# Nine places for the attention bias, stacked operands of six steps in turn, and the first FFN bias added on ScalarE

**Profile.** One profiled execution on the slowest core, in us unless ns is written; L12 is line 12 of the kernel. 1 busy time (PEld: TensorE's weight loads), 2 busy tenths in 40 slices (PEclk: granted clock), 3 DMA queues, 4 the chain that ended last, 5 costly groups with the idle time before them and its releaser, 6 DMA issues.

```text
span 400.7 us, 6706 instructions
## 1 busy us (share of the span) xinstructions
PE 355.0 (89%) x2202; PEld 209.4 (52%) x2202; DVE 288.4 (72%) x1022; ACT 229.6 (57%) x396; POOL 150.0 (37%) x156
## 2 busy tenths in 40 slices
PE   4725689999999999999889999998999999999566
PEld 2314266565656655566546446665566545556132
DVE  2551799879798687599757774999888687895132
ACT  3410265867768653956737457767677664768201
POOL 2205245545454342264434322625546333452010
PEclk9985689999999999999999999999999999999959
DMA  5889999999999840366999631788999654700000
GB/s 164 324 268 240 222 292 303 288 303 336 381 379 308 303 186 1 119 226 235 317 270 244 247 105 62 267 311 280 276 300 334 255 204 164 279 7 0 0 0 28
DMA packets 27571, 88.39 MB, mean 221 GB/s; under 512 B 5064, under 2 KB 15886, under 8 KB 19344
## 3 DMA queue, kind: packets, MB, share of 16 engines
q10 hardware_dynamic: 8936, 61.08, 44.2%
q1 hardware_dynamic: 18600, 26.86, 23.1%
HBM read 81.04 MB, written 6.82 MB: 219 GB/s over the span
## 4 chain that ended last, share of the span: by engine, by line
PE 73%; issue 12%; DVE 6%; DMA 4%; ACT 2%; POOL 1%; SPq 0%; POOLq 0%; ACTq 0%; DVEq 0%
PE ring L843 25%; PE ctx_acc L854 13%; PE score L833 13%; PE ring L745 4%; PE ring L796 3%; PE ring L715 2%; PE ring L701 2%; PE ring L695 2%; DMA k_stack<-scratch_k 2%; PE ring L807 2%; PE ring L753 2%; PE ring L708 1%; PE ring L744 1%; DMA scratch_k<-work 1%; PE ring L862 1%
## 5 line engine op out<-in xcount | busy, mean ns | idle before, releaser
L539 POOL TENSOR_TENSOR bias<-row_max,bias 128x512 f32<-128x512 f32 x128 | 132.3, 1049 | 173.9 <-DVE row_max L1153 173.3
L1153 DVE CUSTOM_DVE_ANT_0 bias<-score,bias 128x512 f32<-128x512 f32 x256 | 166.4, 685 | 20.2 <-issue 18.6
L631 ACT ACTIVATE probs<-ring 128x512 f32<-128x512 f32 x256 | 135.2, 602 | 56.9 <-PE ring L843 54.3
L843 PEld LDWEIGHTS ring<-const,bias 128*128 128x128 f32 x1024 | 114.7, 143 | 35.7 <-issue 25.7
L843 PE MATMUL ring<-const,bias 128*128 128x128 f32 x1024 | 129.2, 276 | 4.2 <-ACT bias L623 3.7
L833 PE MATMUL score<-k_stack,q_stack 73*128 73x512 bf16 x256 | 79.1, 388 | 7.9 <-DVE row_max L1153 7.0
L854 PE MATMUL ctx_acc<-probs,v 128*9 128x512 f32 x512 | 65.6, 594 | 0.0
L623 ACT ACTIVATE bias<-bias,row_max 128x512 f32<-128x512 f32 x64 | 46.0, 721 | 28.0 <-DVE row_max L1153 27.9
L833 PEld LDWEIGHTS score<-k_stack,q_stack 73*128 73x128 bf16 x256 | 28.0, 115 | 51.4 <-DVE row_max L1153 42.9
L1160 DVE TENSOR_SCALAR bias<-bias,row_max 128x512 f32<-128x512 f32 x64 | 46.1, 720 | 0.9
L496 POOL TENSOR_TENSOR rstd<-rstd,minus_half 128x4 f32<-128x4 f32 x10 | 10.3, 1028 | 48.6 <-DVE rstd L961 48.5
(11 more groups left out here) (106 smaller groups left out, 243.3 us busy)
## 6 DMA issues: line engine op xcount, KB each, us to landing
bias<-in_bias_dram ACTq DMA_DIRECT2D x58, 1024.0 KB, 7.7
bias<-in_bias_dram SPq DMA_DIRECT2D x6, 1024.0 KB, 10.1
scratch_q<-work SPq DMA_DIRECT2D x12, 384.0 KB, 3.9
q_stack<-scratch_q SPq DMA_DIRECT2D x16, 288.0 KB
k_stack<-scratch_k SPq DMA_DIRECT2D x48, 96.0 KB
scratch_k<-work SPq DMA_DIRECT2D x12, 128.0 KB, 4.1
w<-in_L_cond_W_dram SPq DMA_DIRECT2D x4, 256.0 KB, 31.5
x<-in_x_t_dram SPq DMA_DIRECT2D x2, 256.0 KB, 2.9
```

The source lines that it names most:

```text
L539: nc.gpsimd.tensor_tensor(tile, top.to_broadcast([P, S]), tile, ALU.subtract).then_inc(shift_pool, 1)
L631: nc.scalar.activation(probs_of(step, j, c), bank_of(("turn", n)), ACT.Exp, scale=-1.0).then_inc(probs_ready, 1)
L843: mm = nc.tensor.transpose(bank[:, t * P:(t + 1) * P], bias[:, head % BIAS_HEADS, t, c * P:(c + 1) * P], ident)
L1153: nc.vector.tensor_tensor_reduce(bias[:, slot, t, :], score[:, m % BANKS, :], bias[:, slot, t, :], 1.0, LOWEST, ALU.add, ALU.max, row_max[ ...
```

**Starting point.**

| what | value |
|---|---|
| median of 3 runs | 408.74 us (404.99 to 410.85) |
| the profiled execution's own time | 402.47 us |
| its span | 400.7 us |
| mean granted TensorE clock | 0.957 of full speed |
| TensorE products busy | 355.0 us (89%) |
| TensorE weight loads busy | 209.4 us (52%) |
| VectorE busy | 288.4 us (72%) |
| ScalarE busy | 229.6 us (57%) |
| GpSimd busy | 150.0 us (37%) |
| chain that ended last | PE 73%, issue 12%, DVE 6%, DMA 4%, ACT 2%, POOL 1% |

**Computes.**

```
def layer(src, mask, t, attention_bias, ...):        # run twice, with two sets of weights
    emb = silu(sin_emb(t)) @ W_ada + b_ada
    scale, shift = split(emb[:, None, :], 2)
    x = ln(src) * (1 + scale) + shift
    q, k, v = heads(x @ Wq + bq), heads(x @ Wk + bk), heads(x @ Wv + bv)   # 16 heads of 8
    scores = einsum('bhqd,bhkd->bhqk', q / sqrt(8), k) + attention_bias    # (2, 16, 512, 512), f32
    probs = softmax(where(mask, -inf, scores))
    x = x + einsum('bhqk,bhkd->bhqd', probs, v).reshape(B, S, D) @ Wo + bo
    h = ln(x) * g2 + beta2
    z = h @ W1 + b1                                                        # 512 hidden features
    return x + (z * sigmoid(1.702 * z)) @ W2 + b2

x = layer(x, ..., L0 weights)
x = ln(gelu(x @ Wi[e] + bi[e]) @ Wo[e] + bo[e] + x) * gamma[e] + beta[e]   # one expert for each batch
x = rotate(x, theta, phi)
x = layer(x, ..., L3 weights)
```

**Patch.**

- The bias has nine places, so a load is issued nine heads ahead. Three heads are loaded at the start, three between the first stacks, three after the parts of the second batch are stored.
- The stacks have six places, used in turn; a load of step 6 or later first waits until the scores of the step six before are done. The key mask's row is loaded with each step, and TensorE no longer waits for mask rows of all heads before its first row of the table.
- Each part of Q is stored once, not in three copies; the load repeats it. The scratch of K has another order of rows to match.
- The first FFN bias is a column for each chunk. ScalarE adds it (a pass from PSUM into SBUF); tanh and the gate's product read the SBUF tile. The TensorE product with the bias and GpSimd's split of the bias rows are gone, and the ring's bank is free after ScalarE's pass.
- The dense weights of layer L0 are loaded after the stacks of step 5, those of L3 after the expert's weights; each layer has its own semaphores.
- The order tables stay, but for one point less in GpSimd's. The tile `squares` takes the memory of `ctx_t`.

```diff
-BIAS_HEADS = 6
+BIAS_HEADS = 9
+STACKS = 6
...
-    "...pppppppp",
+    "..pppppppp",
...
-        q_stack = sb("q_stack", [KR, B * H, S], BF16)
-        k_stack = sb("k_stack", [KR, B * H, S], BF16)
+        q_stack = sb("q_stack", [KR, STACKS * G, S], BF16)
+        k_stack = sb("k_stack", [KR, STACKS * G, S], BF16)
+        key_mask = sb("key_mask", [2 * ROW, S], BF16)[:, :]
...
+        squares = ctx_t
...
-        scratch_q = [nc.dram_tensor(f"scratch_q{b}", (2, PARTS, PARTS, P, S), BF16, kind="Internal").ap() for b in range(B)]
-        scratch_k = [nc.dram_tensor(f"scratch_k{b}", (2, PARTS, P, S), BF16, kind="Internal").ap() for b in range(B)]
+        scratch_q = [nc.dram_tensor(f"scratch_q{b}", (2, PARTS, P, S), BF16, kind="Internal").ap() for b in range(B)]
+        scratch_k = [nc.dram_tensor(f"scratch_k{b}", (2, HD, PARTS, H, S), BF16, kind="Internal").ap() for b in range(B)]
...
-            "hid": lambda n: (act_ready, n + 1),
+            "hid": lambda n: (hid_based, n + 1),
...
                         if s == 0:
-                            sp.dma_start(scratch_q[b][l, p].rearrange("j r n -> r j n"),
-                                         qk_parts[:, p, 0:1, :].to_broadcast([P, PARTS, S])).then_inc(parts_out, 16)
+                            sp.dma_start(scratch_q[b][l, p], qk_parts[:, p, 0, :]).then_inc(parts_out, 16)
                         else:
-                            sp.dma_start(scratch_k[b][l, p], qk_parts[:, p, 1, :]).then_inc(parts_out, 16)
+                            sp.dma_start(scratch_k[b][l, :, p], qk_parts[:, p, 1, :]).then_inc(parts_out, 16)
 
             def load_stacks(step):
...
+                l, b, i = step // NI, step % NI // IB, step % STACKS
+                h0 = (step % IB) * G
                 heads = slice(i * G, (i + 1) * G)
-                src = scratch_q[b][l].rearrange("i j (d h) n -> (i j d) h n", h=H)
-                sp.dma_start(q_stack[0:KP, heads, :], src[:, h0:h0 + G, :]).then_inc(stacks_in[i], 16)
-                src = scratch_k[b][l].rearrange("j (d h) n -> (j d) h n", h=H)
+                if step >= STACKS:
+
+                    sp.wait_ge(scores_ready, TILES * (step - STACKS + 1))
+
+                src = scratch_q[b][l].rearrange("i (d h) n -> (i d) h n", h=H)[:, h0:h0 + G, :].unsqueeze(1)
+                sp.dma_start(q_stack[0:KP, heads, :], src.to_broadcast([PARTS * HD, PARTS, G, S])).then_inc(stacks_in[i], 16)
+                src = scratch_k[b][l].rearrange("d j h n -> (d j) h n")
                 for p in range(PARTS):
                     rows = slice(p * PARTS * HD, (p + 1) * PARTS * HD)
                     sp.dma_start(k_stack[rows, heads, :], src[:, h0:h0 + G, :]).then_inc(stacks_in[i], 16)
+                sp.dma_start(k_stack[KP:KR, heads, :],
+                             key_mask[ROW * b:ROW * b + 1, :].unsqueeze(1).to_broadcast([1, G, S])).then_inc(stacks_in[i], 16)
...
-            for head in range(BIAS_HEADS - 3):
+            for head in range(3):
                 first_bias(head)
-            for l, n in enumerate(LAYERS):
-                sp.dma_start(hid_row[l:l + 1, :], a[f"{n}_cond_b1"]).then_inc(hid_row_in, 16)
...
             store_parts(0)
             sp.wait_ge(key_step, 1)
-            for b in range(B):
-                sp.dma_start(k_stack[KP:KR, b * H:(b + 1) * H, :],
-                             key_mask[ROW * b:ROW * b + 1, :].unsqueeze(1).to_broadcast([1, H, S])).then_inc(key_rows_in, 16)
             sp.wait_ge(parts_out, 16 * 2 * PARTS)
             load_stacks(0)
             for n in range(3):
-                first_bias(BIAS_HEADS - 3 + n)
+                first_bias(3 + n)
                 load_stacks(1 + n)
             store_parts(1)
+            for head in range(6, BIAS_HEADS):
+                first_bias(head)
             sp.wait_ge(parts_out, 16 * 2 * PARTS * 2)
-            load_block(1)
...
+            load_stacks(4)
+            load_stacks(5)
+            dense_weights(0)
             for l, n in enumerate(LAYERS):
...
+                for c in range(FC):
+                    sp.dma_start(b1[:, l, c:c + 1], a[f"{n}_cond_b1"][0:1, c * P:(c + 1) * P].rearrange("a p -> p a")).then_inc(b1_in, 16)
+            load_stacks(6)
+            load_stacks(7)
             for b, e in enumerate(experts):
...
+            dense_weights(1)
+
             for k in range(B, BLOCKS):
                 store_parts(k)
                 sp.wait_ge(parts_out, 16 * 2 * PARTS * (k + 1))
-
-                sp.wait_ge(scores_ready, IB * TILES * (k - 1))
                 load_block(k)
...
+                        nc.scalar.activation(hidden[:, c, :], bank_of(("hid", n)), ACT.Identity, scale=1.0,
+                                             bias=b1[:, k // B, c:c + 1]).then_inc(hid_based, 1)
+                        act.wait_ge(hid_based, n + 1)
                         if c > 1:
                             act.wait_ge(act_ready, n - 1)
-                        nc.scalar.activation(gate[:, c % 2, :], bank_of(("hid", n)), ACT.Tanh, scale=0.851).then_inc(gate_ready, 1)
+                        nc.scalar.activation(gate[:, c % 2, :], hidden[:, c, :], ACT.Tanh, scale=0.851).then_inc(gate_ready, 1)
...
-                    pe.wait_ge(fill_done, 5)
-                    pe.wait_ge(hid_bias_in, 16 * 2)
-                    pe.wait_ge(ffn_w_in, 16 * 4)
-                nc.tensor.matmul(bank, hid_bias[:, l, c * P:(c + 1) * P], ones_bf[:, :], start=True, stop=False)
-                nc.tensor.matmul(bank, w1[:, l, c * P:(c + 1) * P], y[:, :], start=False, stop=True).then_inc(hid_ready, 1)
+                    pe.wait_ge(ffn_w_in[l], 16 * 2)
+                nc.tensor.matmul(bank, w1[:, l, c * P:(c + 1) * P], y[:, :], start=True, stop=True).then_inc(hid_ready, 1)
...
-            pe.wait_ge(key_rows_in, 16 * (1 + B))
             with pe.If(by_query > 0):
...
-                        nc.vector.scalar_tensor_tensor(hidden[:, c, :], gate[:, c % 2, :], 1.0, bank_of(("hid", n)),
+                        nc.vector.scalar_tensor_tensor(hidden[:, c, :], gate[:, c % 2, :], 1.0, hidden[:, c, :],
                                                        ALU.add, ALU.mult).then_inc(act_ready, 1)
```

More of the change, by code:

```diff
@@ L252, in build @@
         bv = sb("bv", [P, 2, D])
-        hid_split = sb("hid_split", [2, PARTS, F], BF16)
-        hid_bias = sb("hid_bias", [P, 2, F], BF16)
+        b1 = sb("b1", [P, 2, FC])
         minus_half = sb("minus_half", [P, QT])
@@ L288, in build @@
         wq, wk = (ctx_tok[:, 2 * n:2 * n + 2, :, :].rearrange("p l i n -> p l (i n)") for n in range(2))
-        ctx_t, y, centred, squares = (sb(n, [P, S]) for n in ("ctx_t", "y", "centred", "squares"))
+        ctx_t, y, centred = (sb(n, [P, S]) for n in ("ctx_t", "y", "centred"))
+        squares = ctx_t
         work = sb("work", [P, FC + 2, S])
@@ L293, in build @@
         qk_parts = work[:, 2:2 + PARTS, :].bitcast(BF16).rearrange("p i (s n) -> p i s n", s=2)
-        hid_row = ctx_raw[0:2, :]
         mask_u8 = probs[:, 0, 0:2, :].bitcast(U8).rearrange("p c (t s) -> p (c t) s", s=S)
-        key_mask = probs[0:2 * ROW, 3, 0, :].bitcast(BF16)[:, 0:S]
         key_rest = probs[0:2 * ROW, 3, 1, :]
@@ L316, in build @@
         qkv_in = [sem(f"qkv_in{l}") for l in range(2)]
-        attn_w_in, ffn_w_in, expert_in = map(sem, ("attn_w_in", "ffn_w_in", "expert_in"))
+        attn_w_in = [sem(f"attn_w_in{l}") for l in range(2)]
+        ffn_w_in = [sem(f"ffn_w_in{l}") for l in range(2)]
+        expert_in = sem("expert_in")
         bias_in = [sem(f"bias_in{n}") for n in range(BIAS_HEADS)]
         parts_out = sem("parts_out")
-        stacks_in = [sem(f"stacks_in{i}") for i in range(NI)]
-        key_rows_in, out_done, by_feature = map(sem, ("key_rows_in", "out_done", "by_feature"))
+        stacks_in = [sem(f"stacks_in{i}") for i in range(STACKS)]
+        ones_row_in, out_done, by_feature = map(sem, ("ones_row_in", "out_done", "by_feature"))
         fill_done, scal_f, ident_ready, ctx_clear, table_in = map(
@@ L329, in build @@
         rot_step, rot_made, rot_ready = map(sem, ("rot_step", "rot_made", "rot_ready"))
-        hid_row_in, hid_step, hid_bias_in = map(sem, ("hid_row_in", "hid_step", "hid_bias_in"))
+        b1_in, hid_based = map(sem, ("b1_in", "hid_based"))
         ln_centred, ln_squared, ln_scaled, ln_var, ln_vareps, ln_rstd, ln_spread, ln_normed, ln_out = map(
@@ L404, in store_parts @@
                         if s == 0:
-                            sp.dma_start(scratch_q[b][l, p].rearrange("j r n -> r j n"),
-                                         qk_parts[:, p, 0:1, :].to_broadcast([P, PARTS, S])).then_inc(parts_out, 16)
+                            sp.dma_start(scratch_q[b][l, p], qk_parts[:, p, 0, :]).then_inc(parts_out, 16)
                         else:
-                            sp.dma_start(scratch_k[b][l, p], qk_parts[:, p, 1, :]).then_inc(parts_out, 16)
```

(58 more changed lines are left out.)

**After the run.** The kernel now needs 0.89% more time.

The changed kernel takes 409.96 us (median of 12 executions, 405.09 to 412.85) against 408.5 us of the kernel before (403.69 to 410.85). The ratio is 1.0089, with an interval from 1.0052 to 1.0125: slower by nearly 1%, where 404 us were forecast. Executions of both kernels spread by about 2%, so one profile may lie some microseconds from another: the two profiles lie 7.1 us apart (spans 400.7 and 407.8 us), about twice the difference by the ratio (0.89% of 408.5 us is 3.6 us). They tell where time goes; the ratios tell how much.

A forecast was written before the change was run, and what follows sets the result against it. With TensorE busy almost without a gap, its own work and the waits at the start and between the layers set the end. 408.7 us less 2 (start), 1.5 (FFN) and 1 (between layers) gave about 404 us, range 397 to 411.

The forecast's parts named there:

- the stretch between the layers: Between the layers: Q's single copy leaves less ahead of K's store, perhaps 1.5 us; one more mask-row issue; 1 us taken.
- bias transfers called neutral: Bias loads: issued behind the same exponentials, transfers keep their times but for three heads; more places bring nothing by themselves.
- The start: Kernel start: without the mask-row wait TensorE enters the table up to 2.81 us sooner, less flags and branch; 2 us taken.
- The FFN: The four FFNs: 16 bias products leave TensorE (6.8 us), ScalarE takes on 16 passes; together a gain of 1.5 us.
- The rival named: ScalarE's FFN passes delay exponentials, about 2 us per FFN; mask row delays stacks; near 415 us; over 2% slower: 0.07.

**Why the prediction was wrong.**

**The main cause.** The scratch of K in DRAM got a new order of rows, so each store of K writes eight groups of 16 rows instead of 128 rows one after the other. That made the last store before the second layer slow, 6.4 us against 1.8 us when that order alone was taken back. So the store was still under way when the packets of a 1 MB bias load came. Three such loads were issued from 6.2 us before to 1.3 us after the first load of the second layer's stacks, and their queue took 72 to 82% of the engines' time in the stretches read, beside 7 to 23% for the queue of the stores and stacks. The first score of the second layer came 14.6 us after that first load was issued, and TensorE had stood without a product for 8.9 us. With only K's stores put back to 128 rows in a row (the rows of K are thereby mixed up, so this is a probe and no usable kernel) the kernel took 400.05 us, ratio 0.9899 (0.9819 to 0.9978) to the kernel before, instead of 1.0089 (1.0052 to 1.0125).

**The step that failed: the stretch between the layers.** The forecast took 1 us of gain there, from Q's single copy with less ahead of K's last store. The new order of K's rows stands in the diff, but the sum put it at nothing, without a reason. In the profiles the stretch lost 10.4 us: 2.0 in the store, 5.9 in the loads, 2.6 because TensorE's granted clock fell from 1.00 to 0.50 of full speed (from 2.4 to 1.2 GHz) while it idled, and the next products ran at half. What the forecast said of Q's single copy fits: with K's stores in rows one after the other, the time from K's last store to the first load was 1.8 us against 4.4 us before, a gain of 2.6 us where 1.5 us was supposed.

**The second failure: bias transfers called neutral.** The forecast said that the transfers keep their times, as each is issued behind the same exponentials, and that VectorE never waited for one. The first is what hurts. The loads hang on the exponentials, the stores and stacks on the projections, and once the store takes 2 us longer, the stack loads slide in among the bias loads. The four loads around the stop were issued 4.1 us before and 0.4, 3.5 and 6.1 us after the first stack load in the kernel before, and 6.2 and 1.8 us before and 1.3 and 4.0 us after it in the changed one. With these four put behind the stacks, no wait was left and the ratio was 0.9882 (0.9764 to 1.0). That nine places bring nothing by themselves fits the mean: with six the changed kernel took 410.67 us, ratio 1.0086 (1.0041 to 1.0131). But the row read for it doesn't show that VectorE never waited for a bias load: it puts 18.6 of 20.2 us down to "issue", which names no releaser, and a wait for the bias can stand under that name. With the mask rows loaded early, VectorE in one execution of 423.49 us stood for 3.3, 4.6 and 4.3 us under it, until the loads of heads 6 to 8, which the change issues behind the second batch's stores, had landed. Whether that lengthens other executions stays open.

**The start: right mechanism, too small a term.** 2 us were taken for the dropped wait on the mask rows, 2.81 us of the chain before; the first score came 3.6 us sooner (39.99 against 43.55 us), and all of it lasted until the last store of K. The forecast held a part of the 2.81 us back for the reading of the flags and the branch, which it thought to hide under the load of the mask rows. They didn't: about 5.4 us of "issue" stand between the release and the first product in both kernels, before from 26.98 us, where the rows had landed, and after from 23.62 us.

**The FFN: a gain of 1.5 us taken, none left.** The forecast took the bias products off TensorE, added ScalarE's passes in three of the four FFNs, and kept a gain. In the first three FFNs ScalarE's two passes set the pace, at 1.24 us for each chunk, and TensorE waits for the last chunk before its last product. The chain of the changed kernel in the second FFN:

```profile
229.33 1.11 PE ring L738 x2
...
230.46 0.70 ACT work L600
...
231.18 0.63 ACT work L605
...
234.90 0.64 ACT work L605
...
235.57 0.70 DVE work L1100
...
236.31 1.12 PE ring L789 x2
```

From the first hidden product to the first product behind those of W2 these three took 0.14 to 0.22 us longer than before (7.94 against 7.73 us here). In the last FFN the stretch from the first hidden product to VectorE's addition of the result took 9.17 against 10.87 us, but ScalarE's passes were not hidden there, as the forecast had it: the chain runs through them from 397.56 to 402.70 us. No gain of it reached the end: the granted clock fell to half about 13 us after GpSimd's last subtraction, against about 17 us before, so more of the products ahead ran at half, and from that subtraction to the end the kernel before took 36.6 us and the changed one 36.5 us.

**The rival named.** It put the loss on exponentials held up by ScalarE's FFN passes, 2 us in each FFN, and on the extra mask row. Neither held: the first three FFNs cost 0.2 us each, and with the mask rows loaded early no gain showed, at a ratio of 1.0087 (0.9969 to 1.0206). The chain names the row because it was the last of five transfers on one queue.

**What stays open.** No view counts how many engines each store used, so why the eight groups are slow is argued from shares of the engines' time: a store of K without a bias load beside it kept them at most six tenths busy in the new order and up to nine tenths in 128 rows one after the other. A correct kernel with Q's single copy and K's rows stored one after the other needs another order of the stacks' rows, which was not tried.

**What to carry to other kernels.**

A new layout in DRAM is a change to every store and load of it, even when no byte more moves: look at the outer dimension that the transfer gets, and cost it by a transfer of the same shape. A transfer that nobody waits for still costs time where a transfer that somebody waits for runs beside it, so list what is in flight at each stop, and what hangs on which engine, before calling a load neutral; here four loads put behind the stacks turned 1.0089 (1.0052 to 1.0125) into 0.9882 (0.9764 to 1.0). And a stop that grows by a few microseconds can cost more than itself: here TensorE came back at half clock after 8.9 us without a product, which cost 2.6 us more.

**What the runs showed of the hardware that was not expected.**

Beside a queue of large packets, a queue of small ones gets little by bytes. From 189 to 195 us of the changed kernel, the bias queue moved 194 packets with 1.46 MB and the stores' queue 150 packets with 0.14 MB (the sums of three stretches of 2 us). The Trainium skill, DMA: Bandwidth & Descriptors, section "Queues, rings and completion order", says that each engine takes turns between its queues packet by packet. The counts of 194 and 150 go in that direction, but a packet there is a group of several descriptors and those counted here are of about 7.5 and 0.9 KB, so no view here shows the turns themselves.
